# Attention outputs routed through DRAM to the projection's layout, with one division per chunk

**Profile.** How to read it: one execution, slowest core, us unless ns; L and a number is a source line. 1 busy time by engine, 2 the same in 40 slices (tenths; PEclk the granted TensorE clock), 3 DMA queues, 4 the chain that set the end, 5 groups by cost and what they waited for, 6 DMA issues and landing times.

```text
span 448.5 us, 8614 instructions
## 1 busy us (share of the span) xinstructions
PE 421.1 (94%) x2572; PEld 128.5 (29%) x2572; DVE 353.7 (79%) x429; ACT 326.8 (73%) x675; POOL 43.0 (10%) x132
## 2 busy tenths in 40 slices
PE   6987898899999999999999999999999999999996
PEld 6641121122222222222222222222222233354442
DVE  5967878889999998999999999999999935243433
ACT  1472067789898988989888888888888889723332
POOL 3037300310000000000000000000000000000000
PEclk8898879999999999999999999999999999999999
DMA  5294070002001000100020020002000250032220
GB/s 155 61 269 122 16 266 2 1 4 55 20 14 48 22 18 2 53 14 18 1 66 18 0 53 14 18 0 53 14 19 0 94 190 24 26 94 70 70 70 23
DMA packets 25578, 23.28 MB, mean 52 GB/s; under 512 B 3778, under 2 KB 22724, under 8 KB 25428
## 3 DMA queue, kind: packets, MB, share of 16 engines
q1 hardware_dynamic: 25120, 22.81, 17.3%
q10 hardware_dynamic: 436, 0.20, 0.2%
HBM read 14.30 MB, written 7.36 MB: 48 GB/s over the span
## 4 chain that ended last, share of the span: by engine, by line
PE 62%; issue 11%; DVE 11%; ACT 11%; POOL 2%; DMA 1%; ACTq 1%; DVEq 0%; POOLq 0%
PE ps L1072 22%; PE ps L1010 12%; PE ps L1036 10%; DVE negmax L835 9%; ACT probs L664 8%; PE ps L1100 6%; PE ps L1107 6%; DMA w_nat<-in_L_attn_w_v_dram 1%; PE ps L1134 1%; POOL resid L473 1%; PE ps L1092 1%; POOL split L480 1%; PE ps L961 1%; DVE o_rec L843 1%; ACT v_all L605 1%
## 5 line engine op out<-in xcount | busy, mean ns | idle before, releaser
L835 DVE TENSOR_REDUCE negmax<-ps 128x1 f32<-128x1024 f32 x256 | 300.7, 1217 | 34.5 <-PE ps L1010 32.7
L664 ACT ACTIVATE probs<-ps 128x512 f32<-128x512 f32 x512 | 269.0, 603 | 35.3 <-PE ps L1036 33.8
L1036 PE MATMUL ps<-q_buf,k_buf 50*128 50x512 bf16 x512 | 161.0, 385 | 9.6 <-ACT probs L664 5.9
L1010 PE MATMUL ps<-k_buf,q_buf 48*128 48x512 bf16 x512 | 149.6, 388 | 6.4 <-DVE negmax L835 4.7
L1072 PE MATMUL ps<-probs,v_st 128*9 128x512 f32 x1024 | 133.9, 595 | 0.0
L1010 PEld LDWEIGHTS ps<-k_buf,q_buf 48*128 48x128 bf16 x512 | 36.2, 94 | 140.1 <-DVE negmax L835 91.3
L1036 PEld LDWEIGHTS ps<-q_buf,k_buf 50*128 50x128 bf16 x512 | 38.8, 93 | 68.0 <-ACT probs L664 56.4
L860 DVE TENSOR_TENSOR probs<-probs,gate_b 128x512 f32<-128x512 f32 x32 | 22.1, 693 | 34.5 <-ACT probs L642 34.5
L642 ACT ACTIVATE probs<-ps 128x512 f32<-128x512 f32 x32 | 19.1, 596 | 33.8 <-PE ps L1100 33.7
L1100 PE MATMUL ps<-h_t,w_sb 128*128 128x512 f32 x64 | 32.7, 595 | 0.2 <-ACT probs L664 0.2
L1107 PE MATMUL ps<-probs,w_sb 128*128 128x512 f32 x64 | 32.4, 592 | 0.0
(11 more groups left out here) (103 smaller groups left out, 180.2 us busy)
## 6 DMA issues: line engine op xcount, KB each, us to landing
w_sb<-in_L_ffn_w_dram SPq DMA_DIRECT2D x16, 256.0 KB, 2.7
q_buf<-q_rows SPq DMA_DIRECT2D x32, 96.0 KB, 2.1
k_buf<-k_rows SPq DMA_DIRECT2D x16, 192.0 KB, 3.2
gate_b<-gate_rows SPq DMA_DIRECT2D x1, 2048.0 KB, 7.1
q_rows<-split SPq DMA_DIRECT2D x3, 384.0 KB, 3.3
v_st<-v_all SPq DMA_DIRECT2D x8, 144.0 KB, 2.1
x_sb<-in_L_attn_x_dram SPq DMA_DIRECT2D x4, 256.0 KB, 5.0
q_buf<-mrow_sb SPq DMA_DIRECT2D x64, 2.0 KB
```

Source lines behind the costliest of these rows:

```text
L664: ac.activation(probs[:, kt % PRING, col_head(i, q, p), :], ps[:, ring_bank(i, q, "exp", p), :], ACT.Exp, scale=SCALE).then_inc(s["exp_don ...
L835: v.tensor_reduce(negmax[:, pair, par, t:t + 1], row_scores[m % 2].rearrange("p a k -> p (a k)"), AX.X, ALU.max, negate=True).then_inc(s[" ...
L1010: mm = pe.matmul(row_scores[m % 2][:, a, :], q_buf[buf][rows, pair, t * P:(t + 1) * P], k_buf[buf // 2][rows, pair, a * 512:(a + 1) * 512] ...
L1036: pe.matmul(ps[:, ring_bank(i, q, "exp", p), :], k_buf[buf // 2][rows, pair, kt * P:(kt + 1) * P], q_buf[buf][rows, pair, :], start=True, ...
```

**Starting point.**

| What | Value |
|---|---|
| Time, median of 3 runs (lowest to highest) | 450.87 us (449.38 to 452.96) |
| The profiled execution: its time, its span | 450.45 us, 448.5 us |
| Busy TensorE / VectorE / ScalarE / GpSimd | 94% / 79% / 73% / 10% of the span |
| Granted TensorE clock, mean; in 40 to 80 us; after 80 us | 0.977; 0.83; 1.00 |
| First copy of `acc` to `o_sb` starts; last one starts | 86.7 us; 388.96 us, and takes 0.60 us |
| Expert steps of TensorE (second matmul, line 1107) start | 398.42, 400.14, 401.85 us |
| VectorE multiply or copy of 128x512 float32 | 693 ns, 692 ns |
| DMA of 96 KB from DRAM to `q_buf`, issue to landing | 2.1 us |
| One DMA issue on SyncE's queue | 0.34 to 0.65 us |

**Computes.**

```python
x = L0_attn_x                                   # (2, 1024, 128)
mod = (silu(c) @ wmod).reshape(2, 6, 1, 128)    # sa, ca, ga, sb, cb, gb
h = layernorm(x) * (1 + ca) + sa
q, k, v = (h @ w.T split into 16 heads of 8)
weights = softmax(q k^T / sqrt(8))
x = x + ga * (concat(weights v) @ w_o.T)
h = layernorm(x) * (1 + cb) + sb
x = x + gb * ffn(h)       # per expert: gelu(xs @ w1[e]) @ w2[e], weighted, scattered back, + bias
```

**Patch.** For each finished unit SyncE sends the four blocks of eight output rows from `o_sb` to a DRAM buffer by DMA, and the row of sums of each head, repeated eight times, to a second one. Per chunk both are loaded back in the layout [head and column, token], which is the projection's, and VectorE takes the reciprocal of the 128x512 sums and multiplies, once per chunk. The turns of outputs and heads on TensorE, the two copies on ScalarE per unit, the small reciprocal and GpSimd's multiply go. For the last chunk the projection moves from behind expert step 2 to behind expert step 5. The ring has all three banks in the steps before step 0, and the turns of the gates move one or two steps ahead and to banks 4 and 5; "skip" entries take a place in the ring's order with no work.

```diff
+        raw_rows = nc.dram_tensor("raw_rows", [HALVES, U // 2, QH * HD, CH], F32).ap()
+        sum_rows = nc.dram_tensor("sum_rows", [HALVES, U // 2, QH * HD, CH], F32).ap()
...
-        PIECES = {-22: ("proj", 5), -21: ("values", 3), -20: ("proj", 6), -19: ("proj", 7), -13: ("clear", 0),
-                  -12: ("gates", 0), -10: ("gate rows", 0)}
-        BESIDE = (-20, -19, -18, -16, -15, -14)
-        PREPARE = {-18: 0, -17: 1, -16: 2, -15: 3, -14: 4, -13: 5, -12: 6}
+        PIECES = {-22: ("proj", 5), -21: ("values", 3), -20: ("proj", 6), -19: ("proj", 7), -14: ("clear", 0),
+                  -13: ("gates", 0), -12: ("gate rows", 0)}
+        BESIDE = (-20, -19, -18, -17, -15, -14)
+        PREPARE = {-18: (0,), -17: (1,), -16: (2, 3), -15: (4,), -14: (5, 6)}
...
-        TAIL_PIECES = {TAIL: ("turn", 0), TAIL + 1: ("proj", 0), TAIL + 2: ("turn", 1), TAIL + 3: ("proj", 1),
-                       TAIL + 6: ("norm", 0), TAIL + 7: ("turn", 2), TAIL + 8: ("proj", 2),
+        HEADS_IN = {1: (0, 1), 2 * KT: (2,), 3 * KT: (3,)}
+        TAIL_PIECES = {TAIL: ("heads", 0), TAIL + 1: ("proj", 0), TAIL + 2: ("heads", 1), TAIL + 3: ("proj", 1),
+                       TAIL + 6: ("norm", 0), TAIL + 7: ("heads", 2), TAIL + 8: ("proj", 2),
                        TAIL + 10: ("ff1", 0), TAIL + 12: ("expert", 0)}
...
-            return exps[:2] + maxima + exps[2:] + [(q, "out", h) for h in range(2) if q % KT == out_step(q, last, h)]
+            skips = [(q, "skip", 0)] if q % STEPS in SKIPS else []
+            return exps[:2] + maxima + skips + exps[2:]
...
+        def filling_past():
+
+            holder = {ps_bank: None for ps_bank in RING}
+            holder[7] = (-LEAD_MB, "max", 1)
+            past = {}
+            for q in range(-LEAD_COL, 0):
+                for _, kind, arg in ring_order(q, False):
+                    if kind == "skip":
+                        continue
+                    at = RING_BANK[(q % STEPS, kind, arg)]
+                    past[(q, kind, arg)] = holder[at]
+                    holder[at] = (q, kind, arg)
+            return past
+
+        FILL_PAST = filling_past()
...
-            if q >= -1:
+            if q >= -LEAD_COL:
                 return RING_BANK[(q % STEPS, kind, arg)]
-            return 4 + arg % 2 if kind == "exp" else 7
+            return 7
...
-            past = RING_PAST[type(i) is int and i > 0][(q, kind, arg)]
-            if past:
+            past = FILL_PAST[(q, kind, arg)] if q < 0 else RING_PAST[type(i) is int and i > 0][(q, kind, arg)]
+            if q < 0 and past is None:
+                eng.wait_ge(s["wo_turned_sb" if ring_bank(i, q, kind, arg) == 4 else "gate_t_sb"], 1)
+            elif past:
                 eng.wait_ge(*ring_done(i, *past))
...
+        def send_output(eng, u_next, half, g):
+
+            eng.wait_ge(s["acc_copied"], u_next)
+            for j in range(QH):
+                rows = slice(j * HD, (j + 1) * HD)
+                at = j * (P // QH)
+                eng.dma_start(raw_rows[half, g][rows, :], o_sb[at:at + HD, :]).then_inc(s["o_sent"], 16)
+                sums = o_sb[at + HD:at + VC, :].rearrange("p (o n) -> p o n", o=1).to_broadcast([1, HD, CH])
+                eng.dma_start(sum_rows[half, g][rows, :].rearrange("(o d) n -> o d n", o=1), sums).then_inc(s["o_summed"], 16)
+
+        def load_heads(eng, n):
+
+            b, half = n // HALVES, n % HALVES
+            groups = slice(b * (G // B), (b + 1) * (G // B))
+            eng.dma_start(heads_t[:, n, :], raw_rows[half, groups].rearrange("g r n -> (g r) n")).then_inc(s["hd_in"], 16)
+            eng.dma_start(resid[:, n, :], sum_rows[half, groups].rearrange("g r n -> (g r) n")).then_inc(s["sums_in"], 16)
...
+                if start_of(i, q, LEAD_ACC):
+                    u, t, _ = stream(i, q, LEAD_ACC)
+                    send_output(sp, u + 1, t % 2, i * 2 + (q + LEAD_ACC) // KT // 2)
+                if type(i) is int and i > 0 and q in HEADS_IN:
+                    done = (i * STEPS + q + LEAD_ACC) // KT + 1
+                    sp.wait_ge(s["o_sent"], 16 * QH * done)
+                    sp.wait_ge(s["o_summed"], 16 * QH * done)
+                    for n in HEADS_IN[q]:
+                        load_heads(sp, n)
...
-            def normalise(u_next, b, quad, half):
-
-                pool.wait_ge(s["o_rec_made"], u_next)
-                pool.tensor_tensor(heads[:, b, half, :, bass.ds(quad * QH * HD, QH * HD)].rearrange("p t (j d) -> p t j d", j=QH), o_raw[:, :, :, 0:HD],
-                                   o_rec[:, :, :].rearrange("p t (j o) -> p t j o", o=1).to_broadcast([P, CT, QH, HD]),
-                                   ALU.mult).then_inc(s["o_made"], 1)
...
+                if type(u_next) is not int or u_next > 1:
+                    ac.wait_ge(s["o_sent"], 16 * QH * (u_next - 1))
+                    ac.wait_ge(s["o_summed"], 16 * QH * (u_next - 1))
                 ac.activation(o_sb[:, :], acc, ACT.Copy).then_inc(s["acc_copied"], 1)
-
-            def copy_out(i, q, u_next, h):
-                ac.wait_ge(s["o_turned"], 2 * u_next - 1 + h)
-                if h == 0 and (type(u_next) is not int or u_next > 1):
-                    ac.wait_ge(s["o_made"], u_next - 1)
-                src = ps[:, ring_bank(i, q, "out", h), 0:CH // 2].rearrange("p (t j w) -> p t j w", t=CT // 2, j=QH)
-                ac.activation(o_raw[:, h * CT // 2:(h + 1) * CT // 2, :, :], src[:, :, :, 0:VC], ACT.Copy).then_inc(s["o_copied"], 1)
...
-            def invert(u_next):
-
-                v.wait_ge(s["o_copied"], 2 * u_next)
-                if type(u_next) is not int or u_next > 1:
-                    v.wait_ge(s["o_made"], u_next - 1)
-                v.reciprocal(o_rec[:, :, :], o_raw[:, :, :, HD]).then_inc(s["o_rec_made"], 1)
-
-            def copy_heads(n):
-                v.wait_ge(s["hd_turned"], n + 1)
-                v.tensor_copy(heads_t[:, n, :], ps[:, 2, :]).then_inc(s["hd_sb"], 1)
+            def normalise_heads(n):
+                v.wait_ge(s["hd_in"], 16 * (max(n, 1) + 1))
+                v.wait_ge(s["sums_in"], 16 * (max(n, 1) + 1))
+                v.reciprocal(resid[:, n, :], resid[:, n, :]).then_inc(s["rec_made"], 1)
+                v.wait_ge(s["rec_made"], n + 1)
+                v.tensor_tensor(heads_t[:, n, :], heads_t[:, n, :], resid[:, n, :], ALU.mult).then_inc(s["hd_made"], 1)
...
-            gates(0, 3)
-            copy_heads(NCH - 1)
-            gates(0, 4)
+            for n in range(3, 6):
+                gates(0, n)
+            normalise_heads(NCH - 1)
+            for n in range(6, 2 * FB):
+                gates(0, n)
             add_projection(NCH - 1)
-            for n in range(5, 2 * FB):
-                gates(0, n)
...
-                if q < 0:
-                    pe.wait_ge(s["exp_done"], XB * u + kt * QH + p + (2 if q == -1 and p == 0 else 1))
-                else:
-                    ring_free(pe, i, q, "exp", p)
+                ring_free(pe, i, q, "exp", p)
...
-            def turn_out(i, q, u_next, h):
-                ring_free(pe, i, q, "out", h)
-                pe.wait_ge(s["acc_copied"], u_next)
-                for t in range(h * CT // 2, (h + 1) * CT // 2):
-                    mm = pe.transpose(ps[:, ring_bank(i, q, "out", h), t % 2 * P:(t % 2 + 1) * P], o_sb[:, t * P:(t + 1) * P], ident[:, :])
-                mm.then_inc(s["o_turned"], 1)
...
-            def turn_heads(n):
-                b, half = n // HALVES, n % HALVES
-                if n > 0:
-                    pe.wait_ge(s["hd_sb"], n)
-                if n == NCH - 2:
-                    pe.wait_ge(s["h2_made"], 1)
-                for t in range(CT):
-                    mm = pe.transpose(ps[:, 2, t * P:(t + 1) * P], heads[:, b, half, t, :], ident[:, :])
-                mm.then_inc(s["hd_turned"], 1)
-
             def project_heads(n):
-                pe.wait_ge(s["hd_sb"], n + 1)
+                pe.wait_ge(s["hd_made"], n + 1)
...
-            expert_step(0, 1, False)
-            pe.wait_ge(s["o_made"], U)
-            turn_heads(NCH - 1)
-            expert_step(0, 2, False)
+            pe.wait_ge(s["acc_copied"], U)
+            for n in range(1, 6):
+                expert_step(0, n, False)
             project_heads(NCH - 1)
-            for n in range(3, 2 * FB):
+            for n in range(6, 2 * FB):
```

More of the change, by code:

```diff
@@ L121, in adaln_block @@
         o_sb = sb("o_sb", [P, CH])
-        o_rec = sb("o_rec", [P, CT, QH])
-        o_raw = sb("o_raw", [P, CT, QH, VC])
-        heads = sb("heads", [P, B, HALVES, CT, D])
         heads_t = sb("heads_t", [P, NCH, CH])
@@ L162, in adaln_block @@
                  "row_mm", "max_done", "max_split", "m_turned", "m_copied", "m_rows_a", "m_rows_b",
-                 "col_mm", "exp_done", "value_mm", "acc_copied", "o_turned", "o_copied", "o_rec_made", "o_made",
-                 "hd_turned", "hd_sb", "proj_mm", "x1_made", "st2", "var2", "rstd2", "xn2", "xn2_turned", "h2_made",
```

(137 more changed lines are left out.)

3 lines of the change are left out of this document (removed).

**After the run.** Run time went down by 1.2%.

The changed kernel took 445.88 us (median of 4 runs, 444.63 to 446.61) beside 450.97 us for the kernel before: a ratio of 0.988, 95% interval 0.984 to 0.993. That is 5.1 us less where 12 us less were forecast. The profiled execution took 446.61 us, its span is 444.8 us, 3.7 us less than before.

The account below looks back on a forecast made before the run. TensorE's own order was taken to set the attention's pace. The terms -14.4 - 3 - 1.5 + 1.5 + 4.5 gave -13 us, taken as -12 because VectorE's limit might absorb some gain: 439 us, range 433 to 446 us.

Parts of the forecast that it names:

- the forecast of the end: After the last attention units: 1 to 2 us of cost for chunks 0 to 2, and a TensorE wait of about 4.5 us.
- The turns out of the attention's steps: Attention steps on TensorE: 32 turns go, each costing 0.48 us of the path; about 30 of them give 14.4 us.
- The filling: While the stream fills: steps fall from 2.90 us to 2.4 to 2.6 us with three banks, about 3 us over nine steps.
- the clock of 0.83: TensorE's granted clock between 40 and 80 us before the change, cited as reason that idling could lower it near 400 us.
- Chunks 0 to 2: Late division on VectorE, 4.1 us with the multiply, about replaces turn and copy there and costs 1 to 2 us.
- 1.5 us returned for the turns that go: Where exponentials set the pace: the last unit's two turns and the turns of heads give back 1 to 3 us.
- 20 us of room: Room for the DMAs of one unit, whose eight issues take about 4 us.
- Chunk 3: Last chunk: DMA and division chain ends at 402 to 403 us, TensorE arrives at 398.2 us and waits about 4.5 us.
- the strongest way to slower: TensorE's idling near 400 us lowers its clock; experts run partly at half speed, about 456 us; slower by over 1%: 0.05.
- the likeliest case: Whole kernel: 439 us, including a TensorE wait of about 4.5 us; chance 0.87 for faster by over 1%.

**Why the prediction was right in its direction and wrong in its size.**

**The cause of the measured outcome.** The new filling steps made the kernel 10.2 us faster by themselves (440.24 us with them alone), and the way through DRAM with its late division made it 6.1 us slower by itself (455.79 us). That way saves TensorE 0.84 us in each unit of the steady attention. It gives more than all of it back in the last part, where nothing is left to hide its chain of eight DMA issues, two landings, a reciprocal of 3.35 us and a multiply. TensorE's order runs into that chain and what hangs on it in four waits of 2.26, 4.83, 4.09 and 4.43 us, and its clock falls to half speed behind the last three. With the four reciprocals left out and the reloads of the expert weights issued ahead of a store, the kernel took 430.96 us.

Below, "copy 1" to "copy 16" are ScalarE's copies of `acc` to `o_sb`, one at the end of each unit, and the final turn is TensorE's last one, of the experts' result. From copy 13 to the final turn the whole change lost 17.4 us (114.2 us became 131.6 us); with both of these edits it lost 2.7 us.

**The step that failed** is the forecast of the end: it had one wait, of 4.5 us, and 1 to 2 us for chunks 0 to 2. The runs show four waits of 15.6 us in all, and a clock that falls behind three of them, worth 4.7 us.

**The turns out of the attention's steps, forecast as -14.4 us: right in mechanism, somewhat too large.** The forecast took 0.48 us for each of 30 turns, 0.96 us a unit. Measured 0.84 us: 20.27 us from copy to copy became 19.43 us. The plain steps stayed at 2.38 us, but the step with the copy went from 2.57 us to 2.71 us. VectorE is now busy 97% of 100 to 300 us (194.11 of 200 us, where it was 186.5 us before), so little more than this could be won from TensorE there.

**The filling, forecast as -3 us: right for the banks, and a second effect was not seen.** From the first exponential to copy 1 it went from 27.9 to 24.0 us, -3.9 us, which is about the third bank at 2.38 us a step. But the first exponential itself came at 52.38 us and not at 58.80 us, 6.4 us earlier. Before, TensorE had waited 2.1 us, until 41.95 us, for GpSimd's split of the first maxima; its clock was at 0.71 and 0.60 in 40 to 45 and 45 to 50 us, and VectorE idled 7.4 us between 40 and 62 us. After, the first turn of maxima stands a step later in TensorE's order, GpSimd is done before it, the clock is 1.00 in both windows (and 0.67 in 50 to 55 us), and VectorE idles 1.6 us. The two windows before, and then after (length, busy us and instructions of PE, PEld, DVE, ACT and POOL, granted clock, DMA share, GB/s):

```profile
40.00:45.00 5.00, 3.05 (x15) 0.64 (x15) 2.36 (x3) 0.27 (x1) 4.57 (x12) 0.71 0.02 4
45.00:50.00 5.00, 5.00 (x28) 0.88 (x24) 3.04 (x4) 0.00 (x0) 1.37 (x6) 0.60 0.02 3
```

```profile
40.00:45.00 5.00, 4.44 (x33) 0.92 (x35) 5.00 (x6) 0.36 (x2) 4.40 (x15) 1.00 0.00 1
45.00:50.00 5.00, 3.86 (x26) 1.39 (x23) 5.00 (x6) 0.79 (x3) 2.55 (x12) 1.00 0.00 0
```

The diff showed this move and the page showed the clock of 0.83; the forecast priced only the banks. That the move of that turn is what kept the clock up is read from the two traces and was not tried alone: GpSimd's preparation was put in another order too. That the filling steps as a whole are worth 10.2 us is shown.

**Chunks 0 to 2, forecast as 1 to 2 us of cost with 1.5 us returned for the turns that go: too small.** From copy 13 to copy 16 the kernel lost 5.74 us net, although six turns of output halves and three of heads had gone from it. The forecast reckoned with VectorE's 4.1 us for chunk 2, but not with the chain ahead of it: the send of its last outputs started at 350.76 us, its sums were back at 360.4 us, and the projection started at 364.66 us, behind the wait of 4.83 us. With the reciprocals left out, that stretch took 60.06 us and not 64.05 us.

The 2.26 us wait for 2 KB of turned maxima wasn't foreseen either. They were sent at 341.19 us, 5.2 us after the 2 MB of gates, which take 7.5 us to land; before the change they were sent 9.0 us after them, and nothing waited. The DMA engines were busy 83% of 335 to 345 us. The forecast had said that the eight issues of a unit have 20 us of room. They have it for themselves, but not for what stands behind them in SyncE's order: in the kernel after they held SyncE from 329.58 to 334.52 us, and maxima that ScalarE had ready at 331.84 us, and the 2 MB behind them, left 2.7 us late. SyncE's issues in the kernel after (start, us):

```profile
334.56 1.35 SPq L366 DMA_DIRECT2D q_buf<-mrow_sb  x2
335.95 0.40 SPq L434 DMA_DIRECT2D gate_b<-gate_rows  x1
...
341.19 1.28 SPq L366 DMA_DIRECT2D q_buf<-mrow_sb  x2
```

That the 2 MB is what slowed the later maxima is argued from the trace; no run moved that load.

**Chunk 3, forecast as a wait of about 4.5 us: the wait was right, and what follows from it was missed.** The wait was 4.09 us. Its two sides were both longer than forecast, by 0.8 us for the chain (13.9 us, not 13.1 us) and by 1.2 us for TensorE's five expert steps (9.8 us, not 8.6 us), so a part of the agreement is luck. The second wait, for weights queued behind the store of this chunk, was not in the sum: 4.43 us. With the reloads ahead of the store the kernel took 438.92 us, 7.0 us less, of which 5.8 us lie behind copy 16. From copy 16 on the loss was 11.64 us, not 4.5 us.

**The clock, told only as the strongest way to slower and priced there at 17 us over the forecast.** It did fall, and cost less: with matmuls whose result nothing reads in three of TensorE's waits the kernel took 441.21 us, 4.7 us less, and the clock stayed at 1.00 in the windows from 355 to 405 us. The mechanism belonged in the likeliest case, since that case itself contained an idle stretch of 4.5 us, and the row of 40 to 80 us showed a lowered clock in this kernel.

The Trainium skill, page "TensorE: Matmul & The Clock Gate", section "What's actually happening", says that a clock gate passes pulses according to how busy TensorE has recently been. By that rule, the trace agrees: the same matmul took 2.07 us behind a wait and 1.02 us later, and ran at full speed when the waits were filled. A wait does not always bring it: with the way through DRAM alone, the projection behind a wait of 4.32 us took 1.16 us, at full clock.

In sum, with its turns shared out by stretch, the forecast had -3 us up to copy 1, -11.5 us from there to copy 13 (24 turns), and +1.6 us for the rest (six turns, the 1.5 us returned, the 1.5 us for chunks 0 to 2 and the wait). The traces show -10.3, -10.7 and +17.4 us. The time lay inside the range by luck: 7.3 us too little credit for the filling made up for nearly half of the 15.8 us missing at the end.

**What to carry to other kernels.**

Work that was moved off the busiest engine into DMAs was cheap here only while other work followed; for the last unit add up the whole chain, issue by issue, and compare it with what the waiting engine still has to do. Then look at what each queue has behind the thing that is new or now comes late: a prefetch that stands behind a store in program order inherits the store's wait. Where TensorE waits some microseconds, price the matmuls behind the wait at half speed as well: so it was behind three of the four waits here. And when a change has two parts, time each alone: here the one in the title cost 6.1 us, and the one named last brought 10.2 us.

**What the runs showed of the hardware that was not expected.**

- Work that nothing reads made the kernel faster: 54 matmuls of 128x512 bf16 in three waits brought 4.7 us, as the granted clock stayed at 1.00, where it was 0.56 to 0.86 in the windows around the waits.
- The issue of a 16 KB DMA on SyncE's queue took 0.31 us (median of 64, 0.29 to 0.48 us) from plain rows and 0.69 us (0.64 to 1.13 us) where one row is repeated eight times. The eight issues of the last unit took 4.6 us. Two of them:

```profile
375.32 0.46 SPq L377 DMA_DIRECT2D raw_rows<-o_sb  x1
375.83 0.65 SPq L379 DMA_DIRECT2D sum_rows<-o_sb  x1
```

- VectorE's reciprocal took 3348 ns for 512 columns and its multiply of the same shape 692 ns. From 16 columns (245 ns) to 512 that is 6.3 ns a column, a line that the two small cases before the change had already given.
